# A recommendation tower on one core: a tenth table by one-hot in four units, a shorter row ring, and reordered small work

## What was changed

`CHOICE` gets a tenth table, which is selected by one-hot in units 1 to 4 (the second to the fifth); in units 0, 5, 6 and 7 its rows are still gathered. The eight tiles of these four units thus gather 16 rows, in four lots rather than five. The ring of rows shrinks from 40 to 29. A one-hot part holds two cells rather than four, in a ring of six rather than three. The third layer of a tile runs one slot later, behind the first products of the next stage. The ids of the first two tiles are loaded by a DMA of their own, ahead of those of the others. The dense copy of unit 0 stands after the seventh table rather than behind the last splits. The tenth table's raw data lie in `pairs` until it is split, so the first load into `pairs` waits for all splits.

```diff
-CHOICE = [25, 24, 23, 22, 20, 18, 13, 12, 7]
-PER_UNIT = [9] * 8
+CHOICE = [25, 24, 23, 22, 20, 18, 13, 12, 7, 6]
+PER_UNIT = [9, 10, 10, 10, 10, 9, 9, 9]
...
-PART = 4
+PART = 2
...
-ROWS_RING = 40
+EARLY_IDS = 2
+ROWS_RING = 29
...
-PARTS_RING = 3
+PARTS_RING = 6
...
 for _T in range(TILES - 3):
-    for _p in range(PIECES):
+    for _p in range(PIECES - 1):
         PIECE_AT.setdefault((_T + 2, _p + 1), []).append((_T, _p))
+    PIECE_AT.setdefault((_T + 3, 0), []).append((_T, PIECES - 1))
...
-                     (eT[:, 2:4, :, :, :].rearrange("p t q i f -> p (t q i f)"), 6)) for k in range(count)]
+                     (eT[:, 2:4, :, :, :].rearrange("p t q i f -> p (t q i f)"), 6),
+                     (pairs[:, :, :, :].rearrange("p b c s -> p (b c s)"), 1)) for k in range(count)]
...
             def bring_back(T):
                 u = T // 2
+                if T == 0:
+                    sp.wait_ge(table_lo_ready, NS)
...
-            sp.dma_start(ids[:, :, :], ids_cols).then_inc(ids_in, 16)
+            sp.dma_start(ids[:, 0:EARLY_IDS, :], ids_cols[:, 0:EARLY_IDS, :]).then_inc(ids_in[0], 16)
             load_spread(0, 0)
             load_table(0)
+            sp.dma_start(ids[:, EARLY_IDS:TILES, :], ids_cols[:, EARLY_IDS:TILES, :]).then_inc(ids_in[1], 16)
...
-            for k in range(3, NS):
+            for k in range(3, PER_UNIT[0]):
                 load_table(k)
...
             load_x(1)
+            for k in range(PER_UNIT[0], NS):
+                load_table(k)
...
-            pool.wait_ge(ids_in, 16)
+            pool.wait_ge(ids_in[0], 16)
             for T in range(TILES):
+                if T == EARLY_IDS:
+                    pool.wait_ge(ids_in[1], 16)
...
-            for k in range(NS):
-                make_part(0, 2 * k)
-                if k in SPLIT_FIRST:
-                    lower_part(k)
-                make_part(0, 2 * k + 1)
+            for k in range(PER_UNIT[0]):
+                for h in range(TABLE_PARTS):
+                    if h == TABLE_PARTS // 2 and k in SPLIT_FIRST:
+                        lower_part(k)
+                    make_part(0, TABLE_PARTS * k + h)
             for n, k in enumerate(SPLIT_ORDER[len(SPLIT_FIRST):]):
                 lower_part(k)
-                if n < PARTS_RING:
-                    make_part(1, n)
+                for h in range(2 * n, min(2 * n + 2, PARTS_RING)):
+                    make_part(1, h)
...
-                        act.wait_ge(table_lo_ready, NS)
+                        act.wait_ge(table_lo_ready, PER_UNIT[0])
...
-            for k in range(NS):
+            for k in range(PER_UNIT[0]):
                 copy_chosen(0, k)
                 if k in EARLY_LOTS:
                     copy_lot(0, EARLY_LOTS[k])
-                for n in {0: [3], 2: [5], 4: [7], 6: [0], 7: [2], 8: [4, 6, 8]}.get(k, []):
+                if k == 6:
+                    copy_dense(0)
+                for n in {0: [3], 2: [5], 4: [7], 6: [0], 7: [2], 8: [4, 6, 8, 9]}.get(k, []):
                     upper_part(n)
-            copy_dense(0)
...
-                        elif u <= 1:
+                        elif u <= 1 or k >= PER_UNIT[u - 1]:
```

More of the change, by code:

```diff
@@ L217, in dlrm_tower @@
         chosen_ps = [pb(f"chosen_ps{i}", [P, 512]) for i in range(2)]
-        ids_in = sem("ids_in")
+        ids_in = [sem("ids_in_early"), sem("ids_in_late")]
         spread_in = [sem(f"spread_in{i}") for i in range(IDS_RING)]
```

## The computation

```python
e = jnp.stack([tbl_0[ids[:, 0]], ..., tbl_25[ids[:, 25]]], axis=1)      # 2048 x 26 x 128
sd = jnp.einsum('bfd,bd->bf', e, dense)
ss = jnp.einsum('bfd,bgd->bfg', e, e)
iu, ju = jnp.triu_indices(26, k=1)
z = jnp.concatenate([dense, sd, ss[:, iu, ju]], axis=1)
h = jnp.concatenate([z, dense], axis=1)                                 # 607 columns
h = jnp.maximum(h @ W_top1 + b_top1, 0.0)                               # 512
h = jnp.maximum(h @ W_top2 + b_top2, 0.0)                               # 256
y = h @ W_top3
```

## Where the time went without the edit

| | before |
|---|---|
| median of 3 runs | 373.96 us (373.8 to 375.33) |
| the profiled execution, its time | 374.63 us |
| its span | 372.8 us |
| PE busy | 342.3 us (92%) |
| POOL busy | 261.4 us (70%) |
| DVE busy | 224.5 us (60%) |
| ACT busy | 152.2 us (41%) |
| PE's waits for `h2T` ahead of the last layer (L659), in all | 5.4 us, 10 times |
| PE's wait for the dense copy (L501) ahead of the first products | 4.1 us, once |

### Its profile

How to read it: one execution, slowest core, us unless ns; L and a number is a source line. 1 busy time by engine, 2 the same in 40 slices (tenths; PEclk the granted TensorE clock), 3 DMA queues, 4 the chain that set the end, 5 groups by cost and what they waited for, 6 DMA issues and landing times.

```text
span 372.8 us, 10500 instructions
## 1 busy us (share of the span) xinstructions
PE 342.3 (92%) x4324; PEld 327.9 (88%) x4324; DVE 224.5 (60%) x705; ACT 152.2 (41%) x228; POOL 261.4 (70%) x279
## 2 busy tenths in 40 slices
PE   4899599999999999989998999989999989998686
PEld 4798599999988999989988999889999989988685
DVE  4799877565845576554754675554854766733132
ACT  2354665444442635344442534344263533333200
POOL 5777877777777777777777777777777777777100
PEclk9999899999999999999999999999999999999999
DMA  6996955455454454545544454454535553423130
GB/s 187 305 296 161 248 113 125 113 115 115 117 108 113 93 122 95 113 120 117 113 98 114 100 118 105 107 130 98 119 87 112 111 109 102 90 77 84 47 54 4
DMA packets 75834, 44.33 MB, mean 119 GB/s; under 512 B 53181, under 2 KB 69677, under 8 KB 75788
## 3 DMA queue, kind: packets, MB, share of 16 engines
q1 hardware_dynamic: 65438, 25.55, 30.4%
q0 software_dynamic: 8704, 17.84, 18.4%
q10 hardware_dynamic: 1646, 0.29, 0.5%
HBM read 37.89 MB, written 5.76 MB: 117 GB/s over the span
## 4 chain that ended last, share of the span: by engine, by line
PE 47%; POOL 27%; DMA 13%; issue 10%; ACT 2%; DVE 1%; ACTq 0%
POOL rows L376 27%; DMA rows<-in_tbl,ids 12%; PE chosen_ps L583 8%; PE chosen_ps L585 8%; PE product L614 8%; PE turned L596 6%; PE layer_ps L648 5%; PE layer_ps L654 5%; PE chosen_ps L580 4%; PE layer_ps L622 2%; PE layer_ps L659 1%; ACT table_hi L468 1%; DMA ids<-in_ids_cols 1%; DMA pairs<-gram_dram 1%; DVE h2T L429 1%
## 5 line engine op out<-in xcount | busy, mean ns | idle before, releaser
L376 POOL DMA_INDIRECT rows<-in_tbl,ids x272 | 260.6, 958 | 84.6 <-issue 78.1
L397 DVE TENSOR_SCALAR onehot<-ids_spread,row_of 128x256 fp32r<-128x256 int32 x576 | 179.5, 378 | 19.6 <-PE chosen_ps L585 15.6
L583 PE MATMUL chosen_ps<-onehot,table_hi 128*128 128x256 f32 x536 | 140.0, 297 | 0.0
L585 PE MATMUL chosen_ps<-onehot,table_lo 128*128 128x256 f32 x536 | 132.0, 282 | 0.0
L585 PEld LDWEIGHTS chosen_ps<-onehot,table_lo 128*128 128x128 f32 x536 | 102.3, 191 | 0.1
L583 PEld LDWEIGHTS chosen_ps<-onehot,table_hi 128*128 128x128 f32 x536 | 101.7, 190 | 0.4 <-DVE onehot L397 0.2
L481 ACT COPY eT<-turned 128x512 f32<-128x512 f32 (+1 forms) x80 | 51.4, 644 | 82.1 <-PE turned L596 82.1
L512 ACT COPY gram<-product 118x416 f32<-118x416 f32 x58 | 50.3, 914 | 56.9 <-PE product L614 53.4
L493 ACT COPY eT<-chosen_ps 128x256 f32<-128x256 f32 x72 | 46.1, 640 | 51.1 <-PE chosen_ps L585 40.5
L426 DVE TENSOR_SCALAR h1T<-layer_ps,b 128x128 f32<-128x128 f32 x62 | 21.7, 350 | 70.3 <-PE layer_ps L648 70.2
L614 PE MATMUL product<-eT 128*54 128x52 f32 x2048 | 59.0, 216 | 5.3 <-ACT eT L501 4.1
(11 more groups left out here) (29 smaller groups left out, 86.9 us busy)
## 6 DMA issues: line engine op xcount, KB each, us to landing
ids_spread<-in_ids_rows SPq DMA_DIRECT2D x72, 128.0 KB
gram_dram<-gram SPq DMA_DIRECT2D x62, 87.8 KB
rows<-in_tbl,ids POOLq DMA_INDIRECT x272, 2.9
eT<-in_tbl SPq DMA_DIRECT2D x6, 512.0 KB, 6.3
pairs<-gram_dram SPq DMA_DIRECT2D x31, 58.5 KB
gram<-in_tbl SPq DMA_DIRECT2D x3, 512.0 KB, 8.6
xT<-in_xT SPq DMA_DIRECT2D x8, 128.0 KB, 5.6
w1p<-in_W_top SPq DMA_DIRECT2D x1, 702.0 KB
```

Source lines behind the costliest of these rows:

```text
L376: nc.gpsimd.indirect_dma_start(out=rows[:, at % ROWS_RING, :], out_offset=None, in_=tables[TABLE_OF[f]], in_offset=bass.IndirectOffsetOnAx ...
L397: made = nc.vector.tensor_scalar(onehot[:, at % PARTS_RING, j, :], ids_spread[:, i % IDS_RING, :], row_of[:, c:c + 1], None, ALU.is_equal)
L583: nc.tensor.matmul(chosen_ps[i % 2][:, 0:UNIT], table_hi[:, k, c, :], hot, start=(c == 0), stop=False)
L585: last = nc.tensor.matmul(chosen_ps[i % 2][:, 0:UNIT], table_lo[:, k, c, :], hot, start=False, stop=(c == CELLS - 1))
```

## Measured

New time over old: 0.9736, so faster.

| | before | changed |
|---|---|---|
| median | 373.88 us (373.33 to 375.33, 4 runs) | 363.75 us (363.02 to 365.14, 4 runs) |
| ratio | | 0.9736, 95% interval 0.9705 to 0.9766 |
| the profiled execution, its time and span | 374.63 us, 372.8 us | 365.14 us, 363.3 us |

The kernel is 2.6% faster, 10.1 us. Measured again later, the changed kernel took 363.94 us, a ratio of 0.9727 (0.9689 to 0.9766). All times here are of executions in the faster of two states of the chip; one execution of the kernel with the third layer put back (372.5 us) fell in the slower state and is left out.

The account below looks back on a forecast made before the run. GpSimd's gathers and a nearly full TensorE were taken to bound the kernel together. Gains of 2 + 3.5 + 6 us exceeded GpSimd's 10.5; with bubbles, 8.5 us was taken, giving 365.5 us, between 362 and 369.5.

Parts of the forecast that it names:

- GpSimd's side: GpSimd's gathers: eight fewer at 1.27 us take 10.1 us off its path, earlier ids maybe 0.5, so it could end 10.5 us sooner.
- a ring of 29 rows is enough: Ring of gathered rows: 29 rows give 37 us of lead, more than was expected to be used.
- TensorE's load per unit: TensorE, ten-table units: 1.9 us of added matmuls less two transposes, 1.6 us more, making 42.1 us of a 42.6 us unit.
- The forecast gain of 2 us in units 1 to 4: Ten-table units 1 to 4: TensorE fills up, so little is won there, 2 us in all.
- Units 5 to 7: Nine-table units after GpSimd gains a lead: TensorE can run at 40.5 rather than 42.6 us a unit, 2 us each.
- The start: First products: with the dense copy no longer behind three splits, they start some 3.5 us sooner.
- the step on bubbles: Last step of the sum: some bubbles will stay, so 8.5 us is taken where GpSimd's path allows 10.5.
- The strongest objection: TensorE already full in units 1 to 4: 6.4 us of matmuls paid with one-hot stalls, only 3.5 us back, 377 us.
- The third layer: TensorE's waits for VectorE: running the third layer later spares part of their 5.4 us.

## Looking back

### Why the prediction was right, and what it left out

**The main cause** is that the tenth table takes eight gathers off GpSimd, which issues them back to back, and that the other edits take just enough waits off TensorE for it to keep up. Neither half gains anything: with all the rest but without the tenth table the kernel took 373.76 us, with the tenth table alone 376.10 us, and with both 363.75 us, beside 373.9 to 374.2 us before.

**GpSimd's side was right.** Eight gathers at 1.27 us and half a microsecond from earlier ids were to end its work 10.5 us sooner; the last gather started at 335.5 us rather than 345.8, the last rows that the end hangs on landed 10.4 us sooner, and the time fell by 10.1 us. That a ring of 29 rows is enough held as well: GpSimd's waits for free rows came to 5.2 us, never over 0.3 us at a time, beside 4.6 us before.

**TensorE's load per unit was nearly right, but the gain fell elsewhere.** Of TensorE's time 42.1 us were forecast for a unit with ten tables and 40.5 us for one with nine (the two stretches that it averaged have a mean of 40.3); the starts of the products show (201.84 - 118.31) / 2 = 41.8 us from stage 5 to 9, and 281.85 - 201.84 = 80.0 us from stage 9 to 13, 40.0 us a unit.

The forecast gain of 2 us in units 1 to 4 did not come: the lead over the kernel before was 3.7 us at stage 1 and 3.5 at stage 9. Unit 1 lost 2.4 us, of which 1.2 us is a wait for one-hots that the prediction lacked, and units 2 to 4 won 2.2. Units 5 to 7 won 7.6 us rather than 6 (a lead of 11.1 at stage 15). That start and units add up to 11.1 us by stage 15, where 11.5 were forecast, is thus in part luck: errors of 2.2 us one way and 1.6 us the other nearly cancel.

**The start was right, and counted for more than it shows.** The first products came 3.7 us sooner (3.5 forecast). With the dense copy put back, the third and the ninth stage began 4.3 us later and the kernel took 366.54 us (ratio 0.9767, interval 0.9688 to 0.9845, too wide to tell it from the changed kernel). TensorE waited 5.0 us ahead of its first products there, and the first 64 of them took 3.23 us in place of 1.81: the granted clock was low behind the gap.

**What failed is the step on bubbles.** The prediction cut the gain from 10.5 to 8.5 us because "some bubbles will stay", and did not mention the parts of two cells in its sum at all. In the middle of the kernel no bubble stayed: TensorE did not wait once between 70 and 322 us. (At the end one came up that was not foreseen: 1.8 us for the last load of `pairs`, which took 4.20 us rather than 2.46.) What keeps bubbles out of the middle is the size of the parts, two one-hot cells handed over at a time rather than four. With parts of four put back the kernel took 371.11 us, 7.2 us more, the largest cost of any edit that was undone alone beside the table. The strongest objection that the prediction named, that the added matmuls would be paid with stalls on one-hots at 377 us, describes the table alone (376.10 us, 5.7 us of such stalls); that the times agree so closely is luck, as it counted on the 3.5 us at the start, which that kernel lacks. The diff held the cure, and I did not see it there.

**The third layer** was to spare part of 5.4 us of waits. Put back in its old slot, it cost TensorE's weight loads 4.2 us of waits, six times 0.7 us; what of that reaches the end is not settled.

**The sum of the small edits** closes only as an estimate. The kernel with the table alone lacks the dense copy's place (4.3 us), the later third layer (4.2 us) and the small parts (5.7 us of waits in its own trace), 14.2 us together. By the starts of the products it is 14.7 us behind the changed kernel at stage 15 (336.58 against 321.90 us) and 12.5 at stage 16 (351.44 against 338.95), since the changed kernel waits there for its last rows. Measured were 12.4 us between the medians, or 11.4 us by the two ratios. By the medians of the kernels with one edit undone, the three cost 2.8, 4.7 and 7.2 us. The ids' own load was not tried alone; GpSimd's first gather moved from 3.5 to 2.8 us.

**Reading TensorE's waits.** The profile page's busy time of TensorE was higher in the slower kernel with parts of four (350.3 us) than in the changed one (346.6 us), and the waits listed for its matmuls were 3.9 us where 7.2 us were lost. Its weight loads showed 6.9 us. In the one wait for one-hots looked at, with parts of four, the matmuls start 0.97 us apart in place of 0.12, and only 0.69 us count as idle, as a matmul of 0.28 us is still marked busy while the next could have begun 0.12 us behind it. The Trainium skill, in "Perfetto Trace Analysis", section "Identifying the Most-Contended Engine", holds the busy share of matmuls to be no good measure of how close TensorE is to its limit, since they are pipelined, and goes by that of weight loads and by the rate of arithmetic. The trace agrees: from 70 to 235 us weight loads were busy 155.36 us with parts of four and 162.10 us with parts of two, 6.7 us apart, matmuls 160.73 and 165.00 us, 4.3 us apart; the kernel with parts of four fell 7.0 us behind between stages 3 and 9.

### What to carry to other kernels

When two engines are nearly full, moving work from one to the other may gain nothing until the receiving engine's waits are gone; test the two halves apart before dropping either. Look for those waits at hand-overs from an engine that is far from full but works in program order: hand over in smaller parts, and put a step that needs another engine's answer behind other work. Count TensorE's waits by its weight loads.

### What the runs showed of the hardware

The gap ahead of the first products costs clock as well. Windows of the kernel with the dense copy put back, then of the changed kernel (us, then busy time of PE, PEld, DVE, ACT and POOL, granted clock, DMA share, GB/s):

```profile
36.00:42.00 6.00, 1.66 (x8) 1.13 (x6) 6.00 (x13) 4.30 (x6) 4.48 (x6) 0.81 1.03 270
42.00:48.00 6.00, 5.29 (x80) 5.22 (x81) 5.07 (x9) 3.06 (x5) 4.78 (x5) 0.62 0.90 223
```

```profile
36.00:42.00 6.00, 5.23 (x90) 4.72 (x89) 6.00 (x14) 4.87 (x6) 4.52 (x5) 1.00 1.05 272
42.00:48.00 6.00, 4.84 (x87) 4.25 (x86) 6.00 (x12) 4.63 (x8) 4.78 (x5) 1.00 0.91 216
```

TensorE was idle for 5 us, the granted clock then averaged 0.62 over 6 us, so for most of them it was at the lower of its two levels, 1.2 rather than 2.4 GHz, and 64 products took 3.23 us. Without the gap it stayed at 1.00, and they took 1.81 us. The Trainium skill says in "TensorE: Matmul & The Clock Gate", section "What's actually happening", that the array's clock is throttled by default and that activity releases it; these rows agree.
